# Key-weight splits behind the first normalisation, and more idle products at the start of a Flamingo block

## The diff under test

POOL waits until VectorE has written batch 0's three context tiles (`context_done`) and its latents (`latents_done`) before it splits the first two quarters of the key weights. The idle products go from 10 to 20 before batch 0's transposes and from 4 to 7 behind them.

```diff
-WARM = (10, 4)
+WARM = (20, 7)
...
             pool.wait_ge(x_var, 1)
             pool.tensor_tensor(rstd[0:L, :, CT], ve[0:L, :, CT], neghalf[0:L, 0:B], ALU.pow
                                ).then_inc(x_rstd, 1)
+            pool.wait_ge(context_done, CT)
+            pool.wait_ge(latents_done, 1)
             for part in range(2):
                 kv_weights_lo(0, part, len(wk_in), wk_hi, wk_lo)
             values_lo(0, 0, val_act, 1)
```

## The program it belongs to

```python
x = x + tanh(g_xattn) * xattn(ctx_1024, layernorm(x), Wq, Wkv, Wo, ln1_w, ln1_b, ln2_w, ln2_b)
x = x + tanh(g_ffn) * moe_ffn(layernorm(x), ...)        # shared expert + top 2 of 4

def xattn(x, latents, Wq, Wkv, Wo, ...):                # 16 heads of 64
    xn = layernorm(x) * ln1_w + ln1_b                   # context rows
    ln = layernorm(latents) * ln2_w + ln2_b
    q = ln @ Wq
    k, v = split(concat([xn, ln], axis=-2) @ Wkv, 2)
    return softmax(q @ k.T / 8) @ v @ Wo                # per head
```

## The kernel as it stood

| | |
|---|---|
| time, median of 3 runs | 195.93 us (195.82 to 196.0) |
| the profiled execution's own time | 195.76 us |
| span of its slowest core (core 7) | 193.9 us |
| spans of all cores | 192.1 to 193.9 us |
| TensorE busy | 181.9 us, 94% |
| VectorE / ScalarE / POOL busy | 107.1 / 89.4 / 51.7 us |
| chain that ended last | TensorE 89%, VectorE 3%, DMA 3%, ScalarE 3% |

### Its profile

How to read it: one execution, slowest core, us unless ns; L and a number is a source line. 1 busy time by engine, 2 the same in 40 slices (tenths; PEclk the granted TensorE clock), 3 DMA queues, 4 the chain that set the end, 5 groups by cost and what they waited for, 6 DMA issues and landing times.

```text
span 193.9 us, 3029 instructions; the slowest of 8 cores (192.1 to 193.9 us)
## 1 busy us (share of the span) xinstructions
PE 181.9 (94%) x1124; PEld 151.1 (78%) x1124; DVE 107.1 (55%) x241; ACT 89.4 (46%) x195; POOL 51.7 (27%) x64
## 2 busy tenths in 40 slices
PE   6349997999999999999999999899999999999993
PEld 6248884987778888879787796388899899898881
DVE  6688997599888777656845834231422311312321
ACT  3223899965799668663856734130111112011110
POOL 1357254861587413112442221003000000000000
PEclk9999999999999999999999999999999999999999
DMA  2798160019402930000000001899930000000001
GB/s 67 189 268 308 44 203 0 2 38 269 149 3 53 274 134 0 3 0 0 0 3 2 5 0 45 279 292 329 299 128 0 3 0 0 0 0 3 0 0 47
DMA packets 10378, 16.68 MB, mean 86 GB/s; under 512 B 1230, under 2 KB 8316, under 8 KB 10364
## 3 DMA queue, kind: packets, MB, share of 16 engines
q1 hardware_dynamic: 10364, 16.49, 28.0%
HBM read 16.26 MB, written 0.23 MB: 85 GB/s over the span
## 4 chain that ended last, share of the span: by engine, by line
PE 89%; DVE 3%; DMA 3%; ACT 3%; SPq 1%; issue 0%
PE bank L652 19%; PE bank L671 14%; PE bank L518 8%; PE bank L393 7%; PE bank L492 7%; PE bank L347 6%; PE bank L348 5%; PE bank L349 5%; PE bank L476 4%; PE bank L616 4%; PE bank L477 4%; PE bank L402 3%; DMA x<-in_x 3%; DVE rows L906 2%; ACT keys L732 2%; PE bank L362 1%
## 5 line engine op out<-in xcount | busy, mean ns | idle before, releaser
L652 PE MATMUL bank<-xnT,raw 128*128 128x224 f32 (+1 forms) x188 | 40.2, 355 | 0.0
L652 PEld LDWEIGHTS bank<-xnT,raw 128*128 128x128 f32 (+1 forms) x188 | 34.9, 189 | 2.8 <-issue 1.4
L1169 DVE TENSOR_TENSOR h<-bank,sl 128x224 f32<-128x224 f32 (+1 forms) x26 | 10.2, 392 | 44.2 <-PE bank L652 36.0
L1240 POOL TENSOR_SCALAR prob<-prob,rinv 112x487 f32<-112x487 f32 x32 | 22.0, 699 | 42.2 <-DVE rinv L979 42.2
L858 ACT ACTIVATE sl<-bank 128x224 f32<-128x224 f32 (+1 forms) x26 | 9.3, 356 | 49.5 <-PE bank L652 49.5
L671 PE MATMUL bank<-raw,h 128*112 128x256 f32 (+1 forms) x120 | 30.3, 382 | 0.0
L761 ACT ACTIVATE prob<-bank,nmax 112x487 f32<-112x487 f32 x32 | 21.1, 664 | 15.2 <-DVE nmax L972 15.2
L671 PEld LDWEIGHTS bank<-raw,h 128*112 128x112 f32 (+1 forms) x120 | 20.8, 176 | 4.5 <-issue 1.5
L942 DVE TENSOR_TENSOR keys<-bank,keys 64x488 fp32r<-64x488 f32 x32 | 21.2, 663 | 1.7 <-ACT keys L732 1.2
L972 DVE TENSOR_REDUCE nmax<-bank 112x1 f32<-112x487 f32 x32 | 19.7, 655 | 2.0 <-PE bank L477 1.9
L732 ACT ACTIVATE keys<-bank 64x488 fp32r<-64x488 f32 x32 | 18.3, 570 | 3.8 <-PE bank L402 3.2
(11 more groups left out here) (114 smaller groups left out, 277.0 us busy)
## 6 DMA issues: line engine op xcount, KB each, us to landing
raw<-in_gate_upT SPq DMA_DIRECT2D x5, 1392.0 KB, 8.8
raw<-in_downT SPq DMA_DIRECT2D x5, 640.0 KB, 9.5
raw<-in_wkv SPq DMA_DIRECT2D x4, 256.0 KB, 7.1
wq<-in_wq SPq DMA_DIRECT2D x1, 1024.0 KB, 10.2
raw<-in_wkv SPq DMA_DIRECT2D x2, 512.0 KB, 10.6
raw<-in_wo SPq DMA_DIRECT2D x1, 1024.0 KB, 7.1
ctx_raw<-in_ctx SPq DMA_DIRECT2D x6, 125.0 KB
raw<-in_downT SPq DMA_DIRECT2D x10, 64.0 KB, 10.8
```

What stands on the lines that cost most here:

```text
L652: mm = pe.matmul(to[n % 2][0:width, 0:N], w[:, c * GU + at:c * GU + at + width], xnT[:, c, :], start=(c == 0), stop=(c == C - 1))
L1240: pool.tensor_scalar(prob[:, n % 4, 0:SK], prob[:, n % 4, 0:SK], rinv[:, n:n + 1], 1.0, ALU.mult, ALU.mult).then_inc(normed, 1)
```

## On the chip

The kernel needs nearly the same time, 0.48% less.

| | before | after |
|---|---|---|
| median of 22 runs | 196.26 us | 195.41 us |
| ratio, 95% interval | 1 | 0.9952 (0.9934 to 0.9971) |
| profiled execution's own time | 195.76 us | 195.28 us |
| its spans by core | 192.1 to 193.9 us | 191.4 to 193.5 us |
| its median core | 193.7 us | 191.95 us |

The ratio leaves out the runs of either kernel (212.9 us and more) in which the cores of one die ran at a lower clock, and one of the kernel after at 197.5 us; the medians above hold them. The kernel is faster by 0.48%, 0.94 us of 196. In the profiled execution the median core gained 1.75 us, the slowest 0.4. Over the 18 compared runs after, the slowest core's span averages 193.35 us at a median core of 191.7; in 16 compared runs of the kernel before, taken with the experiments, the slowest averages 194.2 and the median core 193.3.

A forecast was written before the change was run, and what follows sets the result against it. ScalarE, busy almost without a break from 19.82 us, was taken to set the pace. Gains of 3.7 us together at the first finished keys, less 0.5, gave 195.93 - 3.2 = 192.7 us, range 191.5 to 194.7.

The forecast's parts named there:

- The norms: In the head, with POOL's splits behind the norms, batch 0's last rows are ready near 10.5 us, 2.4 us earlier.
- VectorE's work on PSUM that follows: Behind the norms in the head, VectorE's next work reads PSUM and was expected not to be disturbed by POOL's splits.
- The clock: At the first twelve key products, full pace on TensorE takes 2.64 us instead of 3.77: 1.1 us to win.
- The sum at ScalarE: At the first finished keys, 3.7 us of gain together, less 0.5 us taken off, leaving 3.2 us.
- took off 0.5: In the head, 0.5 us off: later key weights land no earlier and their splits still collide with batch 1's norms.
- The step that failed: From the first finished keys on, ScalarE's earlier start is carried to the end, as TensorE is 94% busy.
- The way to slower that was named: Clock stays at 1.2 GHz through all 27 idle products, lo parts held up: near 196.5 us; chance of slower 0.05.

## Looking back

### Why the prediction was wrong

**The main cause.** The forecast was 3.2 us of gain, 192.7 us; the kernel gained 0.94 us (ratio 0.9952). The change makes the head, the work ahead of the first keys, 3.0 us faster on a typical core, and 1.2 of these are lost before the queries; the slowest core of the profiled execution kept only 0.4. The earlier start shifted later meetings of engines. On five cores POOL's third split of query weights now starts 0.3 to 0.5 us before VectorE's subtraction on the latents, which takes 1.36 us instead of 0.40, and the queries come 0.85 us late. On three cores TensorE idled 1.96 to 2.09 us for a value copy (about 1.5 before), its clock was granted at 0.50 (1.2 instead of 2.4 GHz) for 3.4 us, and the queries come 1.4 to 2.1 us late. On one of these three, the slowest core, VectorE's copies of the first queries then met POOL's split of the second batch's context, took 2.31 us instead of 1.52 and cost another 0.8.

With POOL's third split of query weights put behind VectorE's subtraction on the latents the kernel took 0.9907 of the time before, against 0.9952 for the change alone; with TensorE's idle time filled by repeated products 0.9916; with both 0.9909. The intervals of these three, 0.003 to 0.004 to either side, overlap or touch that of the change alone, so the proof is in the traces: with the split moved the subtraction took 0.40 us on all eight cores and the queries came 3.4 us earlier than before the change. With the idle time filled no core was granted 0.50 there. That this idle time is what makes the clock fall is not shown as firmly, for with the split moved and 1.49 to 1.69 us of it left no core fell either.

**The norms, forecast 2.4 us from keeping POOL away: right.** (The working, 8.76 + 4 x 0.41, gives 10.4 us and not the 10.5 I wrote, so 2.6 us.) They take 1.05 us instead of 3.89, and the first batch's latents are ready at 10.1 us instead of 12.6 (median of the cores). VectorE's work on PSUM that follows was not disturbed by POOL's moved splits, as forecast: 0.67 us for its first copy, before and after. The Trainium skill, SBUF — State Buffer, section "Who interferes with whom", says that VectorE and POOL share one pair of ports, held for a whole instruction by whichever starts first, and that a VectorE instruction with two inputs in SBUF meets this too when POOL's reads SBUF. The trace agrees at the latents' subtraction: POOL's split began at 31.21 us, and such a split takes 1.27 us where nothing meets it; VectorE's subtraction of 0.40 us, started at 31.55, ended at 32.91 = 31.21 + 1.27 + 0.40 + 0.03. I reckoned with this collision at the start of the kernel and did not ask where the same two engines meet later.

**The clock, forecast 1.1 us from running the first key products at full pace: won at TensorE, not passed on.** The twenty products took 7.34 us instead of 9.3 (an estimate, twice the 4.64 of the ten), so the clock was up before the rows came. TensorE started the last part of the first keys 4.2 us earlier (14.7 us instead of 18.9, median of the cores). ScalarE copied them only 3.0 us earlier: on all eight cores its first key copy starts 0.54 us after it starts to copy the fourth quarter of the key weights, which landed at 15.4 to 17.0 us. With the idle products put back to 10 and 4 the median first key copy came 0.2 us later, and the ratio, 0.9935 (0.9885 to 0.9985), is not to be told from that of the whole change; only one core, whose clock stayed at 0.50 up to 20.1 us, copied its first keys at 19.99 and became the slowest. With the idle products alone and POOL's splits where they were, the ratio was 1.0026: four cores lost their clock in the wait for the rows.

**The sum at ScalarE, 3.2 us: close, by luck.** Measured 3.0 at its first key copy. TensorE was ready 4.2 us earlier where the sum had 3.7, and the late weights took 1.2 of them where the sum took off 0.5. The two errors nearly cancelled.

**The step that failed: an earlier start of ScalarE's key copies "is carried to the end, as TensorE is 94% busy".** Of 3.0 us at the third value product, where TensorE waits for ScalarE's first value copy, 1.8 were left when VectorE began on the `lo` part of the first queries. The 94% is an average; between value and query products TensorE waits for ScalarE and VectorE, before the change too (about 1.5 us). A shift of one chain against another changes what is found there. Behind that the rest is carried whole on the typical core, 1.8 us at the queries and 1.7 at the last product. With POOL's third query split moved, 3.4 us arrived at the queries and 2.8 at the end: the moved split delays POOL's later ones into VectorE's copies of the queries (1.91 to 2.10 us instead of 1.52, on all cores).

**The slowest core.** I reasoned with one core's rows and took its gain for the kernel's. In the compared runs the median core gained about 1.5 us and the slowest 0.8, as the distance between them grew from 0.9 to 1.6. Each core meets another of the losses, and each starts the keys when its own weights land: the second slowest core of the profiled execution kept its clock, but its fourth quarter landed last, at 17.0 us. In the 18 compared runs the slowest core was 10 times one whose mean clock was 0.991 or lower; 30 of all 144 core records were.

**The way to slower that was named**, a clock that stays at 1.2 GHz through all the idle products, did not occur; the clock rose, and fell later. The Trainium skill, TensorE: Matmul & The Clock Gate, Part 1, describes a gate with these two levels, set by how busy TensorE has been. The falls here agree as far as they go: each fall near 30 us came within 1.4 us of the end of an idle time of 1.96 us or more. Which of two cores with like idle times falls is not told by it alone: one core, in the run with the idle products alone, idled 2.30 us and kept 1.00, three of the kernel after fell after 1.96 to 2.09.

### What to carry to other kernels

When a head gets faster, follow every engine to the next place where two chains meet, and ask which of two short instructions on POOL and VectorE now comes first; a margin of 0.28 us before the change was all that kept the latents' subtraction free. State such an order with a semaphore where it is held only by luck: one wait of POOL's took the ratio from 0.9952 to 0.9907 here. Then look again, for such a wait moves the meeting on: this one cost VectorE 0.4 to 0.6 us at the next place. Ask of a faster head also which transfer it will now wait for. With several cores read all of them: what is typical and what is slowest can have different causes.

### What was not expected of the hardware

- The granted clock read 1.00 from the start on six of eight cores before, although on core 7, one of them, key products of 488 columns followed each other every 0.41 us up to 17.8 us and every 0.22 us from there. It shows changes; what holds before the first record has to be read from the products' pace.
- A fall of the clock for 3.4 us cost 1.5 to 1.6 us between the third value product and the queries on three cores. Two of them lost another 0.5 ahead of it, in ScalarE's wait for the value weights.
- Of eight cores that run one program on equal shapes, three fell and five did not, and it changed from run to run (30 of 144 core records at 0.991 or lower). What sets this beyond the idle time is open.
- One pair of VectorE's copies cost 1.52, 1.63, 2.02 or 2.31 us, with POOL's splits beside it in different places; it took 2.31 where POOL had started 0.03 us ahead of it and 1.52 where POOL started 0.11 us behind.
